# Four stage borders of an eight-layer kernel: the end of each attention stream interleaved with the feed-forward layer behind it

**Profile.** How to read it: one execution, slowest core, us unless ns; L and a number is a source line. 1 busy time by engine, 2 the same in 40 slices (tenths; PEclk the granted TensorE clock), 3 DMA queues, 4 the chain that set the end, 5 groups by cost and what they waited for, 6 DMA issues and landing times.

```text
span 809.8 us, 10471 instructions; the slowest of 8 cores (796.2 to 809.8 us)
## 1 busy us (share of the span) xinstructions
PE 687.4 (85%) x3720; PEld 479.7 (59%) x3720; DVE 518.0 (64%) x998; ACT 396.1 (49%) x687; POOL 231.1 (29%) x186
## 2 busy tenths in 40 slices
PE   5799888997788879675999999686377799999995
PEld 3555546876555533352676667364254688887884
DVE  5777726152667740548666666888975976677664
ACT  4577864451567763444555456564251433334330
POOL 3145633001000011434565466225585100000000
PEclk9999967999779996788999999889878899999998
DMA  2220000000000025000000000570000000000000
GB/s 60 67 83 23 20 1 1 0 1 1 1 1 2 2 83 146 0 2 0 1 0 1 1 0 1 156 210 1 0 1 0 1 1 1 1 13 1 1 1 13
DMA packets 22821, 18.24 MB, mean 23 GB/s; under 512 B 3321, under 2 KB 21458, under 8 KB 22770
## 3 DMA queue, kind: packets, MB, share of 16 engines
q1 hardware_dynamic: 22770, 17.58, 7.8%
HBM read 16.92 MB, written 0.52 MB: 22 GB/s over the span
## 4 chain that ended last, share of the span: by engine, by line
PE 66%; DVE 17%; ACT 7%; issue 6%; POOL 2%; DMA 1%; SPq 0%; POOLq 0%; DVEq 0%; ACTq 0%
PE banks L1337 14%; PE banks L1195 5%; PE banks L1364 5%; PE banks L1759 5%; PE banks L1770 5%; PE banks L1597 4%; DVE xres L1891 4%; PE banks L1779 3%; PE banks L1248 3%; PE banks L1207 3%; ACT early L774 2%; PE banks L1231 2%; PE banks L1676 2%; DVE mid L2291 2%; DVE max L2289 2%
## 5 line engine op out<-in xcount | busy, mean ns | idle before, releaser
L1337 PE MATMUL banks<-xTr,early_r 128*128 128x512 f32 (+1 forms) x368 | 108.7, 415 | 6.8 <-DVE early L2205 6.8
L1939 DVE TENSOR_REDUCE neg_max<-banks 128x2 f32<-128x512 f32 x128 | 82.4, 687 | 41.6 <-PE banks L1207 41.5
L689 POOL TENSOR_TENSOR early<-early 128x512 f32<-128x512 f32 (+1 forms) x48 | 71.4, 1511 | 55.1 <-DVE early L2205 30.8
L1337 PEld LDWEIGHTS banks<-xTr,early_r 128*128 128x128 f32 (+1 forms) x368 | 68.9, 191 | 29.5 <-DVE early L2205 7.2
L600 POOL TENSOR_TENSOR rstd<-mv,epsc 128x4 f32<-128x4 f32 x12 | 2.4, 201 | 290.3 <-DVE mv L1886 290.3
L774 ACT ACTIVATE early<-banks 128x512 f32<-128x512 f32 x128 | 68.8, 589 | 12.8 <-PE banks L1231 12.6
L2212 DVE TENSOR_TENSOR early_r<-early,wg_upper 128x512 fp32r<-128x512 f32 (+2 forms) x52 | 43.9, 851 | 35.5 <-ACT wg_upper L1007 35.5
L1195 PE MATMUL banks<-xT,aug 128*128 128x256 f32 x192 | 59.0, 438 | 3.9 <-ACT xT L739 1.8
L1102 ACT ACTIVATE mid<-banks,early 128x512 f32<-128x512 f32 x32 | 22.1, 689 | 74.7 <-PE banks L1337 71.0
L1891 DVE TENSOR_SCALAR xres<-r,mv,rstd 128x128 f32<-128x128 f32 x48 | 45.3, 1036 | 11.6 <-POOL rstd L602 11.6
L1337 PE MATMUL banks<-xTr,w_upper 128*128 128x512 f32 x128 | 43.8, 426 | 7.1 <-DVE mid L2344 6.4
(11 more groups left out here) (267 smaller groups left out, 1548.0 us busy)
## 6 DMA issues: line engine op xcount, KB each, us to landing
early<-in_L_ffn_h_wT SPq DMA_DIRECT2D x8, 256.0 KB, 2.8
early<-in_L_ffn_W SPq DMA_DIRECT2D x2, 1024.0 KB
early<-in_L_ffn_Wg SPq DMA_DIRECT2D x2, 1024.0 KB
early<-in_L_ffn_Wl SPq DMA_DIRECT2D x2, 1024.0 KB
mid<-in_L_ffn_Wg SPq DMA_DIRECT2D x1, 1408.0 KB, 9.0
mid<-in_L_ffn_Wu SPq DMA_DIRECT2D x1, 1408.0 KB, 13.1
mid<-in_L_ffn_Wd SPq DMA_DIRECT2D x2, 512.0 KB, 13.8
early<-in_L_ffn_W SPq DMA_DIRECT2D x2, 512.0 KB
```

The costliest lines, as they stand in the source:

```text
L689: pool.tensor_tensor(h, h, share2[0:n, j % 2, :], op=ALU.mult).then_inc(s["scaled"], 1)
L1337: ins = pe.matmul(to, w[a], x[:, b, :], start=(k == 0), stop=(k == 2))
L1939: dve.tensor_reduce(neg_max[:, g % 2, :, hh], bank[2 + hh % 2].rearrange("p (q n) -> p q n", q=2), AX.X, ALU.max, negate=True).then_inc(s[ ...
```

**Starting point.**

| what | value |
| --- | --- |
| median of 3 runs | 808.89 us (805.82 to 812.57) |
| profiled execution | 811.62 us, span of its slowest core 809.8 us |
| PE / DVE / ACT / POOL busy | 85% / 64% / 49% / 29% of the span |
| chain that ended last | PE 66%, DVE 17%, ACT 7% |
| PEclk, in 40 slices of 20.2 us | 9999967999779996788999999889878899999998 |

**Task.**

```python
x = _layernorm(x + _L0_attn_ref(x, ...))   # a0: 16 heads of 8, scores * cos_mat, softmax
x = _layernorm(x + _L0_ffn_ref(x, ...))    # f0
x = _layernorm(x + _L1_attn_ref(x, ...))   # a1: 16 heads of 8, softmax
x = _layernorm(x + _L1_ffn_ref(x, ...))    # f1
... # a2, f2 (experts), a3, f3 (experts)

def _L0_ffn_ref(...):                      # 128 -> 512 -> 512 -> 512 -> 128
    h = silu(x @ w1.T * s1) * (x @ w2.T * s2)
    h = gelu(h @ h1.T * sh1)
    h = gelu(h @ h2.T * sh2)
    return h @ w3.T * s3

def _L1_ffn_ref(x, U1, V1, b1, U2, V2, b2):  # rank 32
    return gelu(x @ U1 @ V1 + b1) @ U2 @ V2 + b2
```

**Modification.** In f0 and f1 the slots 16 to 19 of the stream before are no longer run by the stream's own loop; it hands its `slot` function to the feed-forward layer, which calls it at fixed places in the first step, on PE, ACT and DVE. The waits of `start` are gone there. PE waits instead until the stream's exponentials, maxima and turned (f0) or split (f1) parts are done, since the banks change owner. VectorE runs the first two slots of a1 inside the last layer norm of f0, between its statistics and its scaling, and ACT's write of the ones column, which waits for GpSimd's clearing, moves behind slot -1. Within every slot of both streams, PE turns the maxima after the first scores and transposed scores, not before, and in a0 ACT splits the projections ahead of copying the maxima. The splitting of f0's weights in a0 starts one slot earlier. The hidden tiles of f0 move, with lower parts written over their sources' place.

```diff
-PIECES_FROM = 7
+PIECES_FROM = 6
+AHEAD = 2
...
         def heads(l):                      # ScalarE
-            start(act, l)
+            if l == "a0":
+                start(act, l)
...
             def slot(n):
                 score, up = 0 <= n < NG, n + (3 if l == "a0" else 4)
+                if l == "a0" and 0 <= up < NG:
+                    upper_part(up, 0)
                 if 0 <= n + 1 < NG:
                     maxima(n + 1)
-                if l == "a0" and 0 <= up < NG:
-                    upper_part(up, 0)
...
-            for n in range(-EARLY, NG + EARLY):
+            for n in range(-EARLY, NG):
                 slot(n)
                 if n == -1:
+                    act.wait_ge(*at(s, "zeroed", 1))
+                    act.activation(vh[:, :, :, HD], ...).then_inc(s["ones"], 1)
                     left("v", 0)
+            return slot
...
             def slot(m):                   # TensorE
-                if 0 <= m + 1 < NG:
-                    turn_maxima(m + 1)
                 if lead:
                     scores(m + 2, 0)
                 if score:
                     scores_T(m, 0)
+                if 0 <= m + 1 < NG:
+                    turn_maxima(m + 1)
...
-        def ffn0():
-            start(pe, "f0")
+        def ffn0(slot):
+            pe.wait_ge(*at(attn, "exp_done", HU * NG))
+            pe.wait_ge(*at(attn, "max_done", HU * NG))
+            pe.wait_ge(*at(attn, "turned", 2 * NG))
             pe.wait_ge(w_loaded["f0"], NW["f0"])
-            pe.wait_ge(s["w_lower"], len(SPLIT["a0"]))
+            pe.wait_ge(s["w_lower"], 2)
...
+                    if i == 0:             # after each pair of gated chunks
+                        slot(NG + pair[0] // 2)
+                if i == 0:
+                    pe.wait_ge(s["w_lower"], len(SPLIT["a0"]))
...
+                        if i == 0 and n == 1 and c % 2:
+                            slot(NG + 2 + c // 2)
...
             narrow(0)                      # TensorE, f1
+            slot(NG)
             hidden(0, 0)
             hidden(0, 1)
+            slot(NG + 1)
+            hidden(0, 2)
+            hidden(0, 3)
+            slot(NG + 2)
+            narrow_out(0)
+            slot(NG + 3)
+            pe.wait_ge(*at(attn, "right_evac", RIGHT.index(("o", NB - 1)) + 1))
+            widen(0)
             turn_x(s, 1)
-            hidden(0, 2)
             narrow(1)
-            hidden(0, 3)
-            hidden(1, 0)
-            narrow_out(0)
-            hidden(1, 1)
-            widen(0)
-            hidden(1, 2)
-            hidden(1, 3)
+            for c in range(4):
+                hidden(1, c)
             narrow_out(1)
             widen(1)
...
+        run0, slot0, normed0 = heads("a0") # VectorE
+        run1, slot1, normed1 = heads("a1")
+        run0(-EARLY, NG)
+        ffn0(slot0, normed0, lambda: run1(-EARLY, AHEAD - EARLY))
+        run1(AHEAD - EARLY, NG)
+        ffn1(slot1, normed1)
```

More of the change, by code:

```diff
@@ L184, in build @@
     place["early"] = work0
-    silu = carve(early, 2, TOK)
-    hA, hB, hC = carve(early, 4, TOK), carve(early, 4, TOK), carve(early, 4, TOK)
-    at_hA = place["early"] - 3 * 4 * TOK
     def in_early_r(at, a, n):
         return early_r[:, at:at + a * n].rearrange("p (a n) -> p a n", a=a)
-    hAr = [in_early_r(place["early"], 4, TOK), in_early_r(at_hA, 4, TOK)]
-    hBr = [in_early_r(place["early"] + 4 * TOK, 4, TOK), in_early_r(at_hA + 4 * TOK, 4, TOK)]
-    assert place["early"] + 8 * TOK <= 17700
+    silu = carve(early, 2, TOK)
+    hA, _, hB, _, hC = [carve(early, 4, TOK) for _ in range(5)]
+    at_hA = work0 + 2 * TOK
+    hAr = [in_early_r(at_hA + 4 * TOK, 4, TOK), in_early_r(at_hA, 4, TOK)]
+    hBr = [in_early_r(at_hA + 12 * TOK, 4, TOK), in_early_r(at_hA + 8 * TOK, 4, TOK)]
     place["early"] = work0
@@ L332, in build @@
                "h_upper", "h_lower"],
-        "f1": ["a_full", "a_evac", "h_full", "h_evac", "out_full", "resid"],
+        "f1": ["a_full", "a_evac", "ones_evac", "h_full", "h_evac", "out_full", "resid"],
         "a2": ["a_full", "a_evac", "s_full", "max_done", "exp_done", "rec", "t_full", "t_evac", "c_full", "c_evac",
@@ L839, in heads @@
                 act.activation(table_load[:, 2:3], epsc[:, 0:1], ACT.Exp)
-            act.wait_ge(*at(s, "zeroed", 1))
-            act.activation(vh[:, :, :, HD], turns[:, 0:TPI * HEADS].rearrange("p (t h) -> p t h", h=HEADS),
-                           ACT.Copy, scale=0.0, bias=1.0).then_inc(s["ones"], 1)
-            for n in range(-EARLY, NG + EARLY):
+            for n in range(-EARLY, NG):
                 slot(n)
                 if n == -1:
+                    act.wait_ge(*at(s, "zeroed", 1))
+                    act.activation(vh[:, :, :, HD], turns[:, 0:TPI * HEADS].rearrange("p (t h) -> p t h", h=HEADS),
+                                   ACT.Copy, scale=0.0, bias=1.0).then_inc(s["ones"], 1)
                     left("v", 0)
-        def ffn0():
+            return slot
+        def ffn0(slot):
             s = sems["f0"]
-            start(act, "f0")
             act.wait_ge(w_loaded["f0"], NW["f0"])
@@ L868, in step @@
                         gated_upper(c - 1)
+                    if i == 0 and c == 1:
+                        slot(NG)
                 gated_upper(3)
+                if i == 0:
+                    slot(NG + 1)
                 for n, h in ((1, hB), (2, hC)):
                     for c in range(4):
+                        if i == 0 and (n, c) == (1, 2):
+                            slot(NG + 2)
+                        if i == 0 and (n, c) == (2, 0):
+                            slot(NG + 3)
                         act.wait_ge(*W(s, "a_full", i, 12, 4 * n + c + 1))
@@ L883, in ffn0, with ffn1 @@
                 step(i, i + 1 < STEPS)
-        def ffn1():
+        def ffn1(slot):
             s = sems["f1"]
-            start(act, "f1")
             act.wait_ge(w_loaded["f1"], NW["f1"])
-            for q in qR:
-                act.activation(q[RANK:RANK + 1, :], tabq0[RANK:RANK + 1, 0:2, :].rearrange("p a s -> p (a s)"), ACT.Copy,
-                               scale=0.0, bias=1.0).then_inc(s["a_evac"], 1)
             def narrow(i):
-                act.wait_ge(s["a_full"], i + 1)
+                act.wait_ge(s["a_full"], (1, 3)[i])
                 act.copy(pR[i][0:RANK, :], bank[3 * i][0:RANK, :]).then_inc(s["a_evac"], 1)
@@ L904, in narrow_out @@
             def narrow_out(i):
-                act.wait_ge(s["a_full"], STEPS + i + 1)
+                act.wait_ge(s["a_full"], (2, 4)[i])
                 act.copy(qR[i][0:RANK, :], bank[6 + i][0:RANK, :]).then_inc(s["a_evac"], 1)
             narrow(0)
+            slot(NG)
             gelu(0, 0)
             gelu(0, 1)
+            slot(NG + 1)
+            for q in qR:
+                act.activation(q[RANK:RANK + 1, :], tabq0[RANK:RANK + 1, 0:2, :].rearrange("p a s -> p (a s)"), ACT.Copy,
+                               scale=0.0, bias=1.0).then_inc(s["ones_evac"], 1)
+            gelu(0, 2)
+            gelu(0, 3)
+            slot(NG + 2)
+            narrow_out(0)
+            slot(NG + 3)
             take_xT(s, 1)
-            gelu(0, 2)
             narrow(1)
-            gelu(0, 3)
-            gelu(1, 0)
-            narrow_out(0)
-            for c in range(1, 4):
+            for c in range(4):
                 gelu(1, c)
@@ L1137, in ffn3 @@
                 step(i, i + 1 < STEPS)
[L1139 to L1142, removed]
+        ffn0(heads("a0"))
+        ffn1(heads("a1"))
         attn2()
@@ L1168, in heads @@
             s = sems[l]
-            start(pe, l)
             nxt = (sems[LAYERS[LAYERS.index(l) + 1]], 0)
@@ L1324, in heads @@
             pe.wait_ge(aug_ready, (14, 21)[n])
-            for m in range(-EARLY, NG + EARLY):
+            for m in range(-EARLY, NG):
                 slot(m)
@@ L1338, in split_product, with ffn0 @@
             return ins
-        def ffn0():
-            s = sems["f0"]
-            start(pe, "f0")
+        def ffn0(slot):
+            s, attn = sems["f0"], sems["a0"]
+            pe.wait_ge(*at(attn, "exp_done", HU * NG))
+            pe.wait_ge(*at(attn, "max_done", HU * NG))
+            pe.wait_ge(*at(attn, "turned", 2 * NG))
             pe.wait_ge(w_loaded["f0"], NW["f0"])
-            pe.wait_ge(s["w_lower"], len(SPLIT["a0"]))
+            pe.wait_ge(s["w_lower"], 2)
             def step(i, more):
@@ L1380, in ffn0, with ffn1 @@
                 step(i, i + 1 < STEPS)
-        def ffn1():
-            s = sems["f1"]
-            start(pe, "f1")
+        def ffn1(slot):
+            s, attn = sems["f1"], sems["a1"]
+            pe.wait_ge(*at(attn, "exp_done", HU * NG))
+            pe.wait_ge(*at(attn, "max_done", HU * NG))
+            pe.wait_ge(*at(attn, "split", 2 * NG))
             pe.wait_ge(w_loaded["f1"], NW["f1"])
@@ L1391, in hidden @@
             def hidden(i, c):
-                pe.wait_ge(s["a_evac"], STEPS + i + 1)
```

(38 more changed lines are left out.)

**Outcome.** The edit saved 1.5% of the run time.

The changed kernel takes 797.47 us (797.35 to 799.94, 4 runs) against 807.99 us before on the same chip: a ratio of 0.9846, 95% interval 0.981 to 0.9881. That is 10.5 us less by the medians and about 12 by the ratio. The forecast was 782 us, and its range ended at 797.

The account below looks back on a forecast made before the run. TensorE was taken to bound the kernel around all borders, at half clock. Savings of 7 (first border), 3 (second), 11 (third) and 6 (streams) sum to 27 us, giving 782 us, range 767 to 797.

Parts of the forecast that it names:

- First border: From a0's last slots to f0: interleaving run-out and f0's gated half, which share 17.9 us, gives about 7 us back.
- Second border: From f0 to a1: a1's first split, freed from GpSimd's clearing, starts some 4 us sooner inside the layer norm; 3 us net.
- Streams: Slots of a0 and a1: scores fill the 0.46 us wait for the copy of the values; 6 us for both.
- Third border: From a1 to f1: f1's first half moves into the run-out; 11 us back if the clock stays up for part of f1.
- Later stages: Stages after f1: transfers of later weights start as before, so these stages should only shift.
- strongest way to a slower kernel: Eight run-out slots between matmuls make PE wait, 1 to 2 us each, clock stays 0.5 in both first halves: 815 us.

Follow-up runs that it names:

- second trace: The changed kernel run once more, unaltered, as reference on one chip: 798.26 us, ratio 0.9827 to the kernel before, which took 812.25 us beside it.

**Why the prediction failed, and where it held.**

The change gained 10.5 us in the medians (807.99 to 797.47) where 27 were forecast. The main cause is one border: from a1's last slots to the end of f1 the kernel became 3.8 us longer (41.7 to 45.5 us, mean of eight cores), where the forecast had it 11 us shorter. The other three terms came out near their sizes, the first of them in part by another way than the forecast's.

- **First border, forecast -7 us: -7.3.** From slot 13 of a0 to the end of f0, TensorE's idle time fell from 6.3 to 2.7 us, and its granted clock rose from 0.93 to 0.97. The forecast counted only the hiding, which gave 3.6 us. The clock gave about as much again (an estimate from clocks and lengths: 0.07 x 85.7 less 0.03 x 78.4 us), so that the size was met partly by luck. No run put this border back by itself; with the old order in the slots the stage stayed at 78.6 us, so its gain does not come from that order.
- **Second border, forecast -3 us: -3.0.** a1's first maxima come 5.7 us after f0's last residual, not 8.7. The first split comes 1.9 us after that residual, not 6.5, ahead of GpSimd's clearing and of the layer norm's scaling; the scaling, now later, takes part of the 4.6 us back, as the forecast had it.
- **Streams, forecast -6 us for both: -6.0 in a1, +0.8 in a0 up to slot 13.** With maxima turned behind the scores, TensorE's wait of 0.46 us for the copy of the values is gone, and an a1 slot takes 4.3 us, not 4.8, at full clock. Putting the old order back alone returned a1's stream to 80.3 us, its value of before, from 75.4 in the changed kernel's second trace, and the kernel to 802.1 us against 798.3. In a0 that order changed nothing (109.4 us in both).
- **Third border, forecast -11 us: +3.8. This step failed.** The forecast moved f1's first half "into the run-out, where PE has idle time" and let the clock stay up for part of f1. Three things were wrong.
  - *f1 was not nearly all at half clock.* The forecast took it so from f1's first ten microseconds on the slowest core, at 0.50. Over the whole of f1 that core's granted clock averaged 0.67, and that of the eight cores 0.75; around the first two borders it was 0.93. So there was less to win back from the clock.
  - *There was little to fill.* The trace of before already had it: TensorE was idle for 3.9 of the 13.8 us of run-out and for 1.3 us of f1. f1 began right behind the last projection, with a1's last layer norm running under its first step. No overlap could hide more than 5.2 us, unless the clock rose. It did not: 0.82 before, 0.76 after.
  - *One call stood in the wrong place.* a1's last output projection was put behind f1's `narrow_out(0)`, 6 us of matmuls mostly at half clock, though its input was ready 5.6 us before it ran. The layer norm and with it f1's second step waited, and of the next 6 us, most of them at full clock, TensorE was idle for 2.9 while that chain ran. With that one call moved ahead, the stage took 41.5 and 41.1 us in two traces, clock 0.82. With the whole border put back it took 41.8 us.
- **Later stages, forecast unchanged: +1.0** (478.1 to 479.1 us, +0.7 in the second trace). The runs do not show why.

So the third border's loss comes from the place of that projection, and the forecast gain of 11 us was never there. Even with the projection ahead, the interleaved border is worth at most some tenths of a microsecond: what TensorE's idle time lost in the run-out (3.9 to 1.8 us) it gained in f1 (1.3 to 3.6 us), whose two steps no longer fill each other's waits.

The loss is mostly in the clock, not in the added idle time. At the same mean clock of 0.77, single cores took 44.2 us before and 45.0 us after; the means differ by 3.8 us because more of the stage ran at 0.5. Moving the one call gave back 0.9 us of idle time and 3 us by the clock. The size of the loss also varies: with the old order in the slots and this border as changed, the stage took 43.9 us. Why the clock falls where it does is not settled by these runs.

The forecast's strongest way to a slower kernel was right in kind (run-out slots between matmuls make an in-order engine wait), but it was priced over all eight slots, where one slot of one border did the harm. The time of the slowest core was too coarse to show the 4 us of the moved call: its interval was 6 us wide. The stage shows it, and so does the mean of the eight cores' spans (787.8 to 790.8 us in five runs with the call moved, 791.8 to 793.8 in eight without).

**What to carry to other kernels.**

Before pricing an overlap, read the idle time of the bounding engine in exactly the stretch that is to take the work; it caps what hiding can gain, and here it was 5.2 us against 11 forecast; what goes beyond it must come from the clock, as about half of the first border's 7.3 us did. When the tail of one stage is threaded through the head of the next on an engine that runs in order, put the call that starts the longest chain through other engines (here projection, layer norm, turning) ahead of the longest block of matmuls. A saving in idle time counts only if the granted clock of that stretch stays; read both, stage by stage and on all cores.

**What the runs showed of the hardware.**

- Filling TensorE's idle time did not raise its clock. With the projection ahead of `narrow_out(0)`, and then x turned ahead of `widen(0)` as well, the idle time of the third border's stage fell from 5.4 to 4.1 us and the mean granted clock from 0.82 to 0.77. On cores whose run-out took the same 8.37 us at full clock, f1's idle time fell from 3.6 to 2.3 us and its clock from 0.79 to 0.74, and f1 took 32.5 and 32.7 us. The Trainium skill says in "TensorE: Matmul & The Clock Gate", Part 1, that the throttled state is the default and "activity releases the throttle". The first border agrees (idle 6.3 to 2.7 us, clock 0.93 to 0.97); this stage does not.
- In f1 the clock fell while TensorE was busy, and stayed low while it was busy: in the kernel after (core 7), busy for 1.86 and 1.84 of 2 us in the windows from 282 to 286, it was granted 1.00 and 0.86 there, and 0.50 from 286 to 292, where it was busy all the time. In the kernel before (core 6) the clock was 0.50 from 302 to 316, and TensorE was busy for all of these 14 us.
- The same instructions take different times on the cores of one execution: in the kernel before the third border's stage took 40.1 us at clock 0.86, 41.6 at 0.83 and 44.2 at 0.77. A change of 4 us in one stage can be lost in that.
